# A pipelined attention kernel: squares taken an iteration ahead, one product, two PSUM banks and GpSimd's halves in another order

## The chip, the cores and the metric

The kernel runs on one core of a Trainium2 chip. The metric is the device time of one execution in microseconds. The engines named here are TensorE (PE: matmuls and transposes), ScalarE (ACT), VectorE (DVE), GpSimd (POOL) and SyncE (SP, which only issues DMAs). Each works through its own instructions in the order in which they are written; semaphores are all that ties one engine to another.

## What is computed

For 16 batches of 256 tokens and 256 channels: a conditioned RMS norm, then a transformer layer with a conditioned layer norm, 16 rotary heads of 16 channels, and a GELU feed-forward with 1024 hidden channels. Cut to what matters here:

```python
def _L0_cond_ref(x, c, w_proj, b_proj, rms_weight):   # per batch
    inv = rsqrt(mean(x * x, -1) + 1e-6)               # the squares
    return x * inv * rms_weight * (1.0 + scale) + shift

h = layer_norm(x) * (1 + scale1) + shift1             # affine on ScalarE
q, k, v = heads(h @ wq + bq), heads(h @ wk + bk), heads(h @ wv + bv)
q, k = rotary(q), rotary(k)                           # 256 x 16 per head
attn = softmax(q @ k.T / 4)
x = x + (attn @ v) @ wo + bo
x = x + gelu(norm2(x) @ w1 + b1) @ w2 + b2
```

## The kernel before

Everything stays in float32; where accuracy asks for it, an operand is split in an upper half (a cast to `fp32r`, on ScalarE or VectorE) and a lower half (original less upper, on GpSimd), and three matmuls take the place of one.

**Stages.** `pipeline` (L211 and around) runs an iteration function on every engine for b = -3 to 15. Iteration b holds, all at once: the attention of batch b (scores, exp, product with values), the stacking and the maxima of batch s = b+1, the projection to q, k and v and the rotary step of batch f = b+2, the norms of batch l = b+3, and the output projection of batch b-2. Iterations 4 to 11 are a hardware loop; the others are written out. A feed-forward over all batches follows. So "iteration 9" is one pass of the attention loop, and its length is what the chain below decides.

**TensorE.** An iteration is eight slots, `attend(0)` to `attend(7)`, with other work between them. Slot p computes the scores of head pair p of batch b into PSUM `s2` (`scores`), the scores for the maxima of batch s into PSUM `s1` (`scores_for_max`), and in some slots `mix`, the product of the probabilities of four heads with the values, into `po`. There is one `s2` and one `s1`: `scores(p)` waits for exp p-1 (`exped`), `scores_for_max(p)` for VectorE's maximum p-1 (`maxed`). `mix(b, g)` runs in slot 2g+2, and group 3 of batch b-1 in slot 0 of iteration b. Between slots stand: `stack` (transposes of `tok` into two banks; units u = 1 of batch s after slots 0 and 1, u = 0 of batch f after slots 5 and 6), `maxima_t` and `rows_ab`, the two q/k projections, the v projection, and at the end `project_out` and `x_t` (the transposes of the normed tokens).

**Banks.** Three PSUM banks `mb0` to `mb2` are shared by 16 uses an iteration. The table `USES` deals them, and `bank_free` makes TensorE wait until the last use of the same bank was read. `U_STK0` is uses 10 to 13 (the four halves of stack 0), `U_WO` is 14 (output projection), `U_XT` is 15 (`x_t`).

**ScalarE.** In its order: exp 0, `mix_out` (L585, `po` to `oT`) of group 3, the casts of stack (1, t=0) (L596), exp 1, the casts of stack (1, t=1), the squares of batch l (L664), exp 2, `maxima_row` (L620), `on_upper` (L614), exp 3, `mix_out` 0, `hi(f, 0)` (L605, L606: the upper halves of tile 0 into `tok`), exp 4, `maxima_row`, `hi(f, 1)`, exp 5, `mix_out` 1, the casts of stack (0, t=0), exp 6, casts of stack (0, t=1), exp 7, `mix_out` 2, the affine (L710).

**GpSimd.** Among its work: `inverse_rms` (L420, L423) on the squares; then for the two token tiles of batch f, `add(t)` (L457: the sum of the two rotary products, which ScalarE's `hi(f, t)` waits for) and `lower(t)` (L493, L494: lower halves into `tok`, which wait for `hi(f, t)` and which TensorE's stack 0 waits for).

**VectorE.** Eight maxima (L817) and between them the cast of `hf`, `invert` (L837, the reciprocal of the sums, which come by DMA from `oT`), the RMS scale (L865, L870), `rotate` (L826, L828), the values (L887), the statistics and the residual (L844).

**SyncE.** Per iteration `put_mixed` of groups 2 and 3 of batch b-1 (L321, and L324 for the sums), the maxima to the stacks, `get_mixed`, the load of batch b+4 (L298), `put_rsum`, `get_rsum`, the maxima of the next batch, `put_mixed` of groups 0 and 1.

Of the kernel before, what the change touches and what calls it, by code (L numbers as in the profile page):

```python
# [66 lines left out]
def build(nc, x_in, cond, cond_t, mask, wproj_t, rows48, vecs, bias_row, rope, ident_in,  # L67
          wqkv_in, wo_in, ada1_in, ada2_in, w1_in, w2_in, out):
    with ExitStack() as ctx:
# [138 lines left out]
        def wait(eng, s, value):  # L208

            if not isinstance(value, int) or value > 0:  # L210
                eng.wait_ge(s, value)  # L211
# [12 lines left out]
        def live(b):  # L224
            return not isinstance(b, int) or 0 <= b < NB
# [22 lines left out]
        def by(s, per, n):  # L248
            return lambda batch: (s, batch * per + n)
# [6 lines left out]
                (0, 1, by(v_ready, 1, 1)),  # L256
                (1, 2, by(stk_ready[0], 4, 1)), (2, 2, by(stk_ready[0], 4, 2)),
                (0, 2, by(stk_ready[0], 4, 3)), (1, 2, by(stk_ready[0], 4, 4)),
                (2, -2, by(x2_ready, 1, 1)), (1, 3, by(h_f, 1, 1))]
        (U_STK1, U_MT1, U_AB, U_QK, U_MT0, U_V, U_STK0, U_WO, U_XT) = (  # L260
            (0, 1, 2, 3), 4, 5, (6, 7), 8, 9, (10, 11, 12, 13), 14, 15)

# [19 lines left out]
        def _(sp):  # L282
# [14 lines left out]
            def load_x(b, par):  # L297
                sp.dma_start(X[:, bass.ds(b * NT, NT), :],  # L298
                             x_in[bass.ds(b * SEQ, SEQ), :].rearrange("(t p) n -> p t n", p=P)).then_inc(x_loaded[par], 16)
# [46 lines left out]
                        sp.dma_start(rbc[:, c, :], rows.to_broadcast([8, HD, SEQ])).then_inc(rsum_in, 16)  # L346

            def iteration(b, par, hb):
                put_mixed(b - 1, 1 - par, 1)
                if live(b):  # L350
                    wait(sp, mrow_ready, 2 * b + 2)
                    maxima_to_stacks(par, 1)
                get_mixed(b - 1, 1 - par, 0)
                get_mixed(b - 1, 1 - par, 1)
                if live(b) and live(b + 4):
                    wait(sp, x_loaded[par], (hb + 2) * 16)
                    load_x(b + 4, par)
                put_rsum(b - 1, 1 - par)
                get_rsum(b - 1, 1 - par)
                if live(b + 1):  # L360
                    wait(sp, mrow_ready, 2 * b + 3)
                    maxima_to_stacks(1 - par, 0)
                put_mixed(b, par, 0)
# [20 lines left out]
        def _(pool):  # L384
# [29 lines left out]
            def iteration(b, par, hb):  # L414
# [60 lines left out]
                if last(b + 1):  # L475
                    for k in range(KD):
                        pool.wait_ge(act_setup, 4 + k)
                        g.tensor_tensor(w1[:, 1, k], w1_raw[:, k], w1[:, 0, k].bitcast(F32), ALU.subtract).then_inc(pool_setup, 1)
                add(0)
                add(1)  # L480
                if first(b):

                    for n, (w, raw) in enumerate(((wqkv[:], wqkv_raw), (wo[:], wo_raw))):
                        pool.wait_ge(act_setup, n + 1)
                        g.tensor_tensor(w[:, 1], raw, w[:, 0].bitcast(F32), ALU.subtract).then_inc(pool_setup, 1)

                def lower(t):

                    if live(f):
# [4 lines left out]
                        g.tensor_tensor(slots[:, 1, :, 2, :], src[:, 1],  # L494
                                        slots[:, 1, :, 1, :].bitcast(F32), ALU.subtract).then_inc(tok_ready, 1)

                lower(0)
                lower(1)
                if live(l):
                    wait(pool, mv_ready, l + 1)  # L500
                    g.tensor_tensor(var2[:], mv[:, :, 1], eps_ln[:], ALU.add).then_inc(rstd_s, 1)
                    wait(pool, rstd_s, l + 1)
                    wait(pool, xh_ready, l)
                    g.tensor_tensor(rstd[:], var2[:], neg_half[:], ALU.pow).then_inc(rstd_ready, 1)
# [62 lines left out]
        def _(act):  # L567
# [16 lines left out]
                        wait(act, sums_in, 16 * QUADS * (b - 1))  # L584
                    nc.scalar.copy(oT[:, par, g, :], po[:, 0:SEQ]).then_inc(ot_ready, 1)  # L585

            def stack(n, par, u, t):

                if live(n):
                    for h in range(2):  # L590
                        w = 2 * t + h
                        src = bank((U_STK0, U_STK1)[u][w])[:].rearrange("p (a i n) -> p a i n", a=2, i=4)
                        wait(act, tq_done[u], 4 * n + w + 1)
                        wait(act, s2_done, 8 * (n - 2) + 4 * (u + 1))
                        c = t * P + h * STK
                        nc.scalar.copy(stk[:, :, par, 4 * u:4 * u + 4, c:c + STK], src).then_inc(stk_ready[u], 1)  # L596
# [19 lines left out]
            def maxima_row(n, u):  # L616
                if live(n):
                    wait(act, mt_done, 2 * n + u + 1)
                    wait(act, max_in[u], 32 * n)
                    nc.scalar.copy(mrow[32 * u:32 * u + 8, :], bank((U_MT0, U_MT1)[u])[32 * u:32 * u + 8, 0:SEQ]).then_inc(mrow_ready, 1)  # L620

            def affine2(n, src):

# [27 lines left out]
            def iteration(b, par, hb):  # L651
                f, s, l = b + 2, b + 1, b + 3
                if isinstance(b, int) and b == 0:
                    act.wait_ge(w2_split, 1)
                exp(b, 0)
                mix_out(b - 1, 1 - par, 3)
                stack(s, 1 - par, 1, 0)
                exp(b, 1)
                stack(s, 1 - par, 1, 1)
                if live(l):  # L660
                    wait(act, x_loaded[1 - par], (hb + 2 + par) * 16)
                    wait(act, rin_ready, l)
                    for t in range(NT):
                        q = nc.scalar.activation(sq_junk[:, t, :], X[:, bass.ds(l * NT + t, 1), :].rearrange("p o n -> p (o n)"),  # L664
                                                 ACT.Square, scale=1.0 / float(np.sqrt(D)), accum_out=ss[:, t:t + 1])
                    q.then_inc(squared, 1)
                if first(b):

                    act.wait_ge(ld["wqkv"], 16)
# [13 lines left out]
                    affine2(0, x2_bank0)  # L683
                exp(b, 3)
                mix_out(b, par, 0)
                hi(f, 0)
                if last(b + 1):
                    act.wait_ge(ld["w1"], 16)
# [40 lines left out]
        def _(dve):  # L729
# [116 lines left out]
            def iteration(b, par, hb):  # L846
# [67 lines left out]
                if first(b):  # L914
                    setup_rest()
                maxima(s, 7)
                residual(b - 2)

            def h2_upper(n, par):

# [61 lines left out]
        def _(pe):  # L982
# [159 lines left out]
            def iteration(b, par, hb):  # L1142
                f, s, l, odd = b + 2, b + 1, b + 3, 1 - par

                def attend(p):
                    scores(b, par, p)
                    scores_for_max(s, odd, p)
                    if p == 0:
                        mix(b - 1, odd, 3)
                    elif p % 2 == 0:  # L1150
                        mix(b, par, p // 2 - 1)
                    if last(b) and p >= 5 and p < 7:
                        pe.wait_ge(pool_setup, 4)
                        ff1(0, 0, p - 5)

                attend(0)
                stack(b, s, 1, 0)
                attend(1)
                stack(b, s, 1, 1)
                if last(b):  # L1160
                    x2_t(0, x2_bank0)
                attend(2)
                maxima_t(b, b, 1)
                rows_ab(b, l)
                project_qk(b, f, par, 0)
                attend(3)
                project_qk(b, f, par, 1)
                attend(4)
                maxima_t(b, s, 0)
                project_v(b, s, odd)  # L1170
                attend(5)
                stack(b, f, 0, 0)
                attend(6)
                stack(b, f, 0, 1)
                attend(7)
                project_out(b, b - 2)
                x_t(b, l)
                if last(b):
                    x2_t(1, mb[1])
# [113 lines left out]
```

## Time and profile before

| | |
|---|---|
| Median of 3 runs | 617.5 us (617.46 to 619.82) |
| The profiled execution: its time | 619.0 us |
| The profiled execution: its span | 617.2 us |
| TensorE matmuls busy | 553.4 us, 90% |
| VectorE busy | 402.1 us, 65% |
| ScalarE busy | 375.2 us, 61% |
| GpSimd busy | 361.1 us, 59% |
| Granted TensorE clock, mean | 0.958 |

The profiled execution's time is 1.8 us over its span; that difference lies outside the span. The attention loop stretches from about 50 to 415 us, the feed-forward from there to the end. Rows of the trace in time give a start, a duration, the engine, the line and the tiles; a bracket gives the time for which the engine stood idle just before and what released it. Rows that merge several instructions (x8) have as duration the time from the first's start to the last's end, so a wait inside such a group lengthens it without a bracket.

### The profile page before, as it was taken

Reading aid. Unit: us, or ns where it says so; the run is one execution under the profiler, and the core shown is the slowest. Engines: PE = TensorE matmul, PEld = TensorE weight load, DVE = VectorE, ACT = ScalarE, POOL = GpSimd, SP = SyncE. Lnnn points to the kernel's source line nnn. Section 1 sums busy time; section 2 is a strip of 40 time slices with the busy share of each in tenths; the row PEclk is TensorE's granted clock in tenths of the full one; section 3 lists DMA queues with packets and bytes.
Section 4 is the critical chain, followed back from the end, with each engine's and each line's share of the span. In section 5 each row is a group of like instructions: output and inputs, shape, how many; then the busy total and the mean of one; then the engine's idle time right before and its main releaser. Section 6 shows DMA issues by size and latency. Waiting matters only on the chain.

```text
span 617.2 us, 15256 instructions
## 1 busy us (share of the span) xinstructions
PE 553.4 (90%) x5469; PEld 452.8 (73%) x5469; DVE 402.1 (65%) x684; ACT 375.2 (61%) x698; POOL 361.1 (59%) x451
## 2 busy tenths in 40 slices
PE   4458899899999999999999998786999999999997
PEld 4236666676677667667766765466999999999997
DVE  6566787788778778777877865524434565665541
ACT  5133677888897888889788877543343343333331
POOL 3363655557555755755575562326777777767764
PEclk9985699999999999999999998876999999999999
DMA  8300011122112112211211211111000000000011
GB/s 272 122 1 1 3 37 54 56 82 79 53 59 72 58 48 80 78 48 58 71 53 54 72 56 43 48 55 53 19 18 19 35 17 17 22 29 17 17 36 35
DMA packets 34894, 31.55 MB, mean 51 GB/s; under 512 B 7266, under 2 KB 33522, under 8 KB 34852
## 3 DMA queue, kind: packets, MB, share of 16 engines
q1 hardware_dynamic: 34852, 30.99, 15.5%
q8 instruction: 26, 0.43, 0.3%
q14 instruction: 16, 0.13, 0.1%
HBM read 17.61 MB, written 12.85 MB: 49 GB/s over the span
## 4 chain that ended last, share of the span: by engine, by line
PE 75%; ACT 7%; DVE 6%; issue 6%; POOL 4%; DMA 1%; SPq 0%; DVEq 0%; ACTq 0%; POOLq 0%
PE mb L984 32%; PE s L984 25%; PE po L984 10%; ACT prob L573 4%; PE mb L1073 3%; ACT stk L596 2%; PE mb L1083 2%; DVE nmax L817 2%; POOL qk L457 1%; PE mb L1138 1%; DMA prob<-in_ada 1%; DVE rot L828 1%; PE mb L1187 1%; DVE rot L826 1%; POOL tok L494 1%
## 5 line engine op out<-in xcount | busy, mean ns | idle before, releaser
L817 DVE TENSOR_REDUCE nmax<-s 128x4 f32<-128x1024 f32 x128 | 156.0, 1219 | 43.8 <-PE s L984 43.7
L573 ACT ACTIVATE prob<-s 128x1024 f32<-128x1024 f32 x128 | 132.5, 1035 | 26.7 <-PE s L984 26.2
L984 PE MATMUL s<-stk 64*128 64x256 f32 x1024 | 107.3, 319 | 15.7 <-ACT prob L573 12.0
L984 PE MATMUL s<-hT,tok 128*128 128x256 f32 x768 | 106.9, 290 | 3.2 <-ACT qk L639 3.2
L984 PEld LDWEIGHTS s<-stk 64*128 64x128 f32 x1024 | 74.6, 194 | 43.5 <-issue 16.0
L984 PE MATMUL mb<-w,stk 128*128 128x256 f32 x768 | 101.9, 282 | 2.1 <-POOL stk L534 2.1
L984 PEld LDWEIGHTS s<-hT,tok 128*128 128x128 f32 x768 | 99.3, 196 | 4.4 <-issue 4.4
L984 PEld LDWEIGHTS mb<-w,stk 128*128 128x128 f32 x768 | 96.2, 190 | 2.6 <-POOL stk L534 2.6
L984 PE MATMUL mb<-wqkv,hT 128*128 128x512 f32 (+1 forms) x384 | 80.2, 351 | 0.0
L596 ACT CAST stk<-mb 128x512 fp32r<-128x512 f32 x128 | 69.2, 597 | 17.4 <-PE mb L1073 16.6
L984 PE MATMUL po<-prob,val 128*32 128x256 f32 x1024 | 70.7, 395 | 0.0
L984 PEld LDWEIGHTS mb<-wqkv,hT 128*128 128x128 f32 x384 | 60.0, 192 | 9.2 <-issue 0.4
L639 ACT ACTIVATE qk<-s,vec 128x256 f32<-128x256 f32 x64 | 26.8, 473 | 63.8 <-PE s L984 63.8
L433 POOL TENSOR_TENSOR hT<-hf,hT 128x512 fp32r<-128x512 f32 x16 | 20.4, 1277 | 75.8 <-DVE hT L853 75.8
L457 POOL TENSOR_TENSOR qk<-rot 128x512 f32<-128x512 f32 x32 | 43.1, 1346 | 36.2 <-DVE rot L828 36.2
L950 DVE CAST stk<-rot 128x512 fp32r<-128x512 f32 x32 | 35.1, 1100 | 37.1 <-ACT rot L639 37.1
L534 POOL TENSOR_TENSOR stk<-qk,stk 128x512 fp32r<-128x512 f32 x32 | 41.5, 1299 | 27.1 <-DVE stk L950 27.1
L639 ACT ACTIVATE rot<-s,vec 128x256 f32<-128x256 f32 x64 | 26.8, 475 | 36.2 <-PE s L984 36.2
L534 POOL TENSOR_TENSOR stk<-rot,stk 128x512 fp32r<-128x512 f32 x32 | 41.4, 1295 | 11.3 <-DVE stk L950 11.3
L1073 PE MATMUL mb<-ident,tok 64*128 64x64 f32 x896 | 44.9, 239 | 0.0
L984 PEld LDWEIGHTS po<-prob,val 128*32 128x32 f32 x1024 | 27.1, 111 | 20.6 <-issue 1.9
L605 ACT CAST tok<-qk 128x512 fp32r<-128x512 f32 x32 | 19.8, 620 | 34.2 <-POOL qk L457 33.6
(137 smaller groups left out, 821.1 us busy)
## 6 DMA issues: line engine op xcount, KB each, us to landing
mixed<-oT SPq DMA_DIRECT2D x32, 256.0 KB, 2.2
X<-in_x SPq DMA_DIRECT2D x16, 256.0 KB, 3.5
on<-mixed SPq DMA_DIRECT2D x32, 128.0 KB
rbc<-rsums SPq DMA_DIRECT2D x32, 128.0 KB
out<-rot SPq DMA_DIRECT2D x16, 256.0 KB, 2.1
prob<-in_ada SPq DMA_DIRECT2D x2, 512.0 KB, 5.8
oT<-in_w SPq DMA_DIRECT2D x1, 1024.0 KB, 9.3
w_raw<-in_w SPq DMA_DIRECT2D x1, 1024.0 KB, 7.3
```

Of the source, the lines that this page charges most:

```text
L433: g.tensor_tensor(hT[:, par, 1], hf[:], hT[:, par, 0].bitcast(F32), ALU.subtract).then_inc(hT_ready, 1)
L457: g.tensor_tensor(qk[:, t, :], rot[:, t, 0, :], rot[:, t, 1, :], ALU.add).then_inc(summed, 1)
L534: g.tensor_tensor(g_l[:, par, m, :], g_f[i], g_h[:, par, m, :].bitcast(F32), ALU.subtract).then_inc(g_ready, 1)
L573: nc.scalar.activation(prob[:, (p // 2) % 2, 2 * (p % 2):2 * (p % 2) + 2].rearrange("p j t n -> p (j t n)"), s2[:].rearrange("p j t n -> p ...
L596: nc.scalar.copy(stk[:, :, par, 4 * u:4 * u + 4, c:c + STK], src).then_inc(stk_ready[u], 1)
L605: nc.scalar.copy(slots[:, 0, :, 1:3, :], src[:, 0].to_broadcast([P, NH, 2, HD]))
L639: a = nc.scalar.activation(g_f[i][:, u, :], ff_bank(m), ACT.Gelu, bias=vec[:, V_F1 + m:V_F1 + m + 1])
L817: v.tensor_reduce(dst[:, 8 * u:8 * u + 2, :, i:i + 1], s1[:], AX.X, ALU.max, negate=True).then_inc(maxed, 1)
L950: v.tensor_copy(g_h[:, par, 2 * i:2 * i + 2, :], g_f[i]).then_inc(g_hi, 1)
L984: return nc.tensor.matmul(o, lhs, rhs, start=start, stop=stop, skip_group_check=True)
L1073: a = nc.tensor.transpose(bank(halves[h])[:, c:c + STK], src[r, 4 * u + i, :].bitcast(F32), ident[r, r])
L1083: a = nc.tensor.transpose(bank(k)[:, t * P:(t + 1) * P], nmax[:, u, t, :], ident[:])
```

## The change

Five things move; no arithmetic is added or taken away.

1. **Squares.** The squares of batch b+4 are taken in iteration b behind exp 3 and `mix_out` 0, ahead of `hi(f, 0)`. They were those of batch b+3, ahead of exp 2. The load of batch b+4 goes to the head of SyncE's iteration.
2. **Product slot.** `mix(b-1, 3)` moves from slot 0 to slot 1. On ScalarE its `mix_out` moves from behind exp 0 to behind exp 1, and the casts of stack (1, t=0) are split: one half behind exp 0, one behind exp 1.
3. **Banks.** `U_WO` takes bank 1 and `U_XT` bank 2; they had 2 and 1.
4. **Lower halves.** GpSimd runs add 0, lower 0, add 1, lower 1; it ran add 0, add 1, lower 0, lower 1.
5. The last iteration names its bank for `project_out` and `residual` by hand.

```diff
-                (2, -2, by(x2_ready, 1, 1)), (1, 3, by(h_f, 1, 1))]
+                (1, -2, by(x2_ready, 1, 1)), (2, 3, by(h_f, 1, 1))]
...
             def iteration(b, par, hb):
+                if live(b) and live(b + 4):
+                    wait(sp, x_loaded[par], (hb + 2) * 16)
+                    load_x(b + 4, par)
                 put_mixed(b - 1, 1 - par, 1)
...
-                if live(b) and live(b + 4):
-                    wait(sp, x_loaded[par], (hb + 2) * 16)
-                    load_x(b + 4, par)
...
-                add(0)
-                add(1)
...
+                add(0)
                 lower(0)
+                add(1)
                 lower(1)
...
+            def square(n, loaded, count):
+                if live(n):
+                    wait(act, loaded, count)
+                    wait(act, rin_ready, n)
+                    for t in range(NT):
+                        q = nc.scalar.activation(sq_junk[:, t, :], X[:, bass.ds(n * NT + t, 1), :].rearrange("p o n -> p (o n)"),
+                                                 ACT.Square, scale=1.0 / float(np.sqrt(D)), accum_out=ss[:, t:t + 1])
+                    q.then_inc(squared, 1)
...
                 exp(b, 0)
+                stack(s, 1 - par, 1, 0, 0)
+                exp(b, 1)
+                stack(s, 1 - par, 1, 0, 1)
                 mix_out(b - 1, 1 - par, 3)
-                stack(s, 1 - par, 1, 0)
-                exp(b, 1)
                 stack(s, 1 - par, 1, 1)
...
                 mix_out(b, par, 0)
+                square(b + 4, x_loaded[par], (hb + 3) * 16)
                 hi(f, 0)
...
-                residual(b - 2)
+                residual(b - 2, mb[2] if last(b) else None)
...
-                    if p == 0:
+                    if p == 1:
                         mix(b - 1, odd, 3)
-                    elif p % 2 == 0:
+                    elif p and p % 2 == 0:
                         mix(b, par, p // 2 - 1)
...
-                project_out(b, b - 2)
+                project_out(b, b - 2, mb[2] if last(b) else None)
```

**GpSimd, the two token tiles of an iteration.** The lines are `add` (qk<-rot) and `lower` (tok<-qk,tok); a bracket names the semaphores that an instruction waits for. Before:

```order
L457 TENSOR_TENSOR qk<-rot 128x512 [waits hi_ready,rotated]
...
L457 TENSOR_TENSOR qk<-rot 128x512 [waits hi_ready]
L493 TENSOR_TENSOR tok<-qk,tok 128x16x16 [waits hi_ready]
L494 TENSOR_TENSOR tok<-qk,tok 128x16x16
L493 TENSOR_TENSOR tok<-qk,tok 128x16x16 [waits hi_ready]
```

And now:

```order
L457 TENSOR_TENSOR qk<-rot 128x512 [waits hi_ready,rotated]
L485 TENSOR_TENSOR tok<-qk,tok 128x16x16 [waits hi_ready]
L486 TENSOR_TENSOR tok<-qk,tok 128x16x16
...
L457 TENSOR_TENSOR qk<-rot 128x512 [waits hi_ready]
L485 TENSOR_TENSOR tok<-qk,tok 128x16x16 [waits hi_ready]
```

The second sum, on which ScalarE's `hi(f, 1)` waits, now stands behind the lower halves of tile 0, which themselves wait for `hi(f, 0)`.

**ScalarE, from exp 0 to exp 5** (prob<-s is an exp, oT<-po a `mix_out`, stk<-mb casts of a stack, tok<-qk the two casts of `hi`). Before:

```order
L573 ACTIVATE prob<-s 128x1024
L585 COPY oT<-po 128x256
L596 CAST stk<-mb 128x2x4x64 x2
L573 ACTIVATE prob<-s 128x1024
L596 CAST stk<-mb 128x2x4x64 x2
L664 ACTIVATE sq_junk,ss<-X 128x256 x2
L573 ACTIVATE prob<-s 128x1024
L620 CAST mrow<-mb 8x256
```

And now:

```order
L573 ACTIVATE prob<-s 128x1024
L596 CAST stk<-mb 128x2x4x64
L573 ACTIVATE prob<-s 128x1024
L596 CAST stk<-mb 128x2x4x64
L585 COPY oT<-po 128x256
L596 CAST stk<-mb 128x2x4x64 x2
L573 ACTIVATE prob<-s 128x1024
...
L585 COPY oT<-po 128x256
L628 ACTIVATE sq_junk,ss<-X 128x256 x2
L605 CAST tok<-qk 128x16x32
```

`mix_out` and half of the casts went behind exp 1, and the squares from ahead of exp 2 to ahead of `hi(f, 0)`. From there on the order is as it was: exp 4, the row of maxima, `hi(f, 1)`, exp 5.

**TensorE, the end of an iteration** (slot 7, the output projection, `x_t`, slot 0 of the next). Before:

```order
L984 MATMUL s1<-stk 128x256 [waits maxed]
L984 MATMUL s1<-stk 128x256 x3
L984 MATMUL mb2<-wo,onT 128x256 [waits stk_ready0,ont_ready]
L984 MATMUL mb2<-wo,onT 128x256 x11
L1138 MATMUL mb1<-ident,xh 128x128 [waits stk_ready0,xh_ready]
L1138 MATMUL mb1<-ident,xh 128x128 x3
```

And now:

```order
L991 MATMUL s1<-stk 128x256 [waits maxed]
L991 MATMUL s1<-stk 128x256 x3
L991 MATMUL mb1<-wo,onT 128x256 [waits stk_ready0,ont_ready]
L991 MATMUL mb1<-wo,onT 128x256 x11
L1145 MATMUL mb2<-ident,xh 128x128 [waits stk_ready0,xh_ready]
L1145 MATMUL mb2<-ident,xh 128x128 x3
```

The rows read alike but for the bank. Bank 1 was last written by the fourth half of stack 0 (use 13), bank 2 by the second half (use 11). So the output projection, which waited for the cast of use 11, now waits for that of use 13, and `x_t` the other way round.

## Rows read from the trace of the kernel before

**Rows 1.** Busy time by engine, five loop iterations: busy us (x instructions), granted clock, DMA share
```profile
150.00:250.00 100.00, 94.18 (x1136) 68.67 (x1137) 78.95 (x126) 84.83 (x156) 59.18 (x87) 1.00 0.20 64
```

**Rows 2.** TensorE in time, iteration 9: start, us, line, out<-in, [idle before <-releaser]
```profile
264.70 0.74 PE L984 MATMUL s<-stk 64*128 64x256 f32 x8
265.37 1.07 PE L984 MATMUL po<-prob,val 128*32 128x256 f32 x16
...
267.91 0.30 PE L984 MATMUL mb<-ident_r,tok 64*128 64x64 f32 x2 [0.23 <-ACT stk L596]
...
269.24 0.74 PE L984 MATMUL s<-stk 64*128 64x256 f32 x8 [0.55 <-ACT prob L573]
...
279.36 0.73 PE L984 MATMUL s<-stk 64*128 64x256 f32 x8
280.41 0.30 PE L984 MATMUL mb<-ident_r,tok 64*128 64x64 f32 x2 [0.32 <-POOL tok L494]
...
280.98 1.06 PE L984 MATMUL s<-stk 64*128 64x256 f32 x8
...
283.57 0.71 PE L984 MATMUL s<-stk 64*128 64x256 f32 x8
284.21 1.69 PE L984 MATMUL mb<-wo,onT 128*128 128x256 f32 x12
...
286.27 0.73 PE L984 MATMUL s<-stk 64*128 64x256 f32 x8
```

**Rows 3.** ScalarE in time, iteration 9, columns as in rows 2
```profile
265.87 1.02 ACT L573 ACTIVATE prob<-s 128x1024 f32<-128x1024 f32 x1
...
270.00 0.46 ACT L664 ACTIVATE sq_junk<-X 128x256 f32 x1
...
276.36 0.62 ACT L605 CAST tok<-qk 128x512 fp32r<-128x512 f32 x1 [1.39 <-POOL qk L457]
...
277.40 1.02 ACT L573 ACTIVATE prob<-s 128x1024 f32<-128x1024 f32 x1
...
278.68 0.62 ACT L605 CAST tok<-qk 128x512 fp32r<-128x512 f32 x1
...
279.90 1.03 ACT L573 ACTIVATE prob<-s 128x1024 f32<-128x1024 f32 x1
...
282.15 1.04 ACT L573 ACTIVATE prob<-s 128x1024 f32<-128x1024 f32 x1
```

**Rows 4.** GpSimd in time, iteration 9
```profile
275.04 1.29 POOL L457 TENSOR_TENSOR qk<-rot 128x512 f32<-128x512 f32 x1 [0.77 <-DVE rot L828]
...
278.61 0.75 POOL L493 TENSOR_TENSOR tok<-qk,tok 128x256 fp32r<-128x256 f32 x1
...
280.01 0.73 POOL L493 TENSOR_TENSOR tok<-qk,tok 128x256 fp32r<-128x256 f32 x1
```

**Rows 5.** SyncE's DMA issues in time, iteration 9
```profile
267.18 0.36 SPq L321 DMA_DIRECT2D mixed<-oT  x1
```

**Rows 6.** SyncE's DMA issues in time, iteration 15
```profile
415.79 0.36 SPq L321 DMA_DIRECT2D mixed<-oT  x1
```

**Rows 7.** VectorE in time: iteration 9
```profile
272.17 0.87 DVE L865 SCALAR_TENSOR_TENSOR X<-X,rin,mb 128x256 f32 x2 [0.66 <-POOL rin L423]
```

**Rows 8.** VectorE in time: iteration 15
```profile
418.43 0.35 DVE L837 RECIPROCAL rsum<-sums 128x32 f32<-128x32 f32 x1 [2.47 <-DMA sums<-oT]
```

**Rows 9.** TensorE in time: end of iteration 0, which projects nothing out
```profile
91.80 0.63 PE L1138 MATMUL mb<-ident,xh 128*128 128x128 f32 x4 [0.72 <-ACT stk L596]
```

**Rows 10.** GpSimd in time, ahead of the loop (iteration -2)
```profile
40.21 3.24 POOL L457 TENSOR_TENSOR qk<-rot 128x512 f32<-128x512 f32 x1 [0.37 <-DVE rot L828]
```

**Rows 11.** Busy time by engine where the loop ends
```profile
380.00:400.00 20.00, 15.51 (x144) 9.89 (x144) 9.32 (x15) 11.16 (x16) 7.44 (x6) 0.87 0.17 56
```

**Rows 12.** TensorE in time, in the stretch of rows 11
```profile
381.00 1.22 PE L984 MATMUL s<-stk 64*128 64x256 f32 x8 [2.20 <-DMA stk<-mrow]
382.15 1.93 PE L984 MATMUL po<-prob,val 128*32 128x256 f32 x16
```

More of the change, by code:

```diff
@@ L478, in iteration @@
                         g.tensor_tensor(w1[:, 1, k], w1_raw[:, k], w1[:, 0, k].bitcast(F32), ALU.subtract).then_inc(pool_setup, 1)
-                add(0)
-                add(1)
[L481 to L485, printed above, removed]
                 def lower(t):
@@ L495, in lower @@
                                         slots[:, 1, :, 1, :].bitcast(F32), ALU.subtract).then_inc(tok_ready, 1)
+                add(0)
                 lower(0)
+                add(1)
                 lower(1)
+                if first(b):
+                    for n, (w, raw) in enumerate(((wqkv[:], wqkv_raw), (wo[:], wo_raw))):
+                        pool.wait_ge(act_setup, n + 1)
+                        g.tensor_tensor(w[:, 1], raw, w[:, 0].bitcast(F32), ALU.subtract).then_inc(pool_setup, 1)
                 if live(l):
@@ L585, in mix_out, with stack @@
                     nc.scalar.copy(oT[:, par, g, :], po[:, 0:SEQ]).then_inc(ot_ready, 1)
-            def stack(n, par, u, t):
+            def stack(n, par, u, t, half=None):
                 if live(n):
-                    for h in range(2):
+                    for h in range(2) if half is None else (half,):
                         w = 2 * t + h
@@ L655, in iteration @@
                 exp(b, 0)
+                stack(s, 1 - par, 1, 0, 0)
+                exp(b, 1)
+                stack(s, 1 - par, 1, 0, 1)
                 mix_out(b - 1, 1 - par, 3)
-                stack(s, 1 - par, 1, 0)
-                exp(b, 1)
                 stack(s, 1 - par, 1, 1)
[L660 to L666, printed above, removed]
+                if first(b):
+                    square(0, x_loaded[0], 16)
                 if first(b):
```

## The prediction, made before the changed kernel ran

> **What bounds the kernel now.** I read first the busy time by engine, then the engines in time through one loop iteration, then the waits inside it. The stretch from 150 to 250 us [rows 1] has TensorE at matmuls for 94.18 of 100 us at a granted clock of 1.00; the next engine, ScalarE, has 84.83. So TensorE bounds the loop, but ScalarE is near enough to bound single places. Iteration 9 lasts from slot 0 at 264.70 to the next slot 0 at 286.27, 21.57 us [rows 2]. TensorE shows three brackets in it: 0.23 us for a cast ahead of stack (1, t=1), 0.55 us for exp 1 ahead of slot 2, 0.32 us for GpSimd's lower halves ahead of stack (0, t=0). A fourth wait hides inside slot 6: its eight matmuls took 1.06 us where slot 0's took 0.74, so 0.32 us for VectorE's maximum. Together 1.4 us an iteration; that is all there is to win, and the rest, some 20.2 us, is TensorE's own work.
>
> **The squares.** On ScalarE they stood between the casts of stack (1, t=1) and exp 2. The exp behind them started 0.8 us after the first square at 270.00 [rows 3], so they cost 0.8 us there. TensorE needs exp 2 only for slot 3, far behind, so the place they leave gives TensorE nothing by itself. Their new place, ahead of `hi(f, 0)`, has 1.39 us of idle [rows 3] in which ScalarE waits for GpSimd's sum: 0.8 fits in, cost nothing. If the cover went, it would be 0.8 us on the chain below; 0.6 us of slack is left. What they feed comes early: VectorE's scale waited 0.66 us for GpSimd's `rin` [rows 7], and that wait goes. The load at the head of SyncE's queue is a 0.4 us issue ahead of waits that end later; cost nothing.
>
> **The product's slot.** What is late in the head of an iteration is ScalarE: the affine must end before exp 0. Exp 0 runs from 265.87 to 266.89 [rows 3], slot 1 can start at 266.94. Before, TensorE filled that time with the product (1.0 us) and a stack. Now it has slot 0 (to 265.37), the stack (0.6, to 266.0) and then 0.9 us of nothing. Slot 1 at 266.94, product behind it at 267.6 to 268.6, stack (1, t=1) to 269.2, slot 2 at 269.2. Before it was 269.24 [rows 2]. The waits of 0.23 and 0.55 us are gone, one of 0.9 us has come: gain 0.0.
> It moves `mix_out` 3 as well. ScalarE: exp 0 to 266.9, half a cast pair (0.5), exp 1 some 0.55 us behind the start of slot 1 (as exp 5 at 279.90 stands 0.54 behind slot 5 at 279.36 [rows 2, 3]), so at 267.5, a half cast at 268.4, `mix_out` 268.9 to 269.3. SyncE issued the `mixed` DMA at 267.18 [rows 5]; now 269.3. Queued behind it are the two DMAs of the sums, and VectorE's reciprocal waits for these, with the scale and the rotary step queued behind the reciprocal. In iteration 15, where nothing hides it, the reciprocal at 418.43 started 2.64 us after the `mixed` issue at 415.79 [rows 6, 8]. So it starts at 271.95, takes 0.3, and the scale starts at about 272.3 against 272.17 [rows 7]. The squares' gain of 0.66 us is spent; the rotary step comes 0.15 us later. Bounds: 0 if the DMAs take 0.2 us less, 0.7 if their issue meets the maxima's DMAs; I take 0.15.
>
> **The lower halves by tile.** Here lies the largest term. Before: add 0 from 275.04 to 276.33 [rows 4], `hi(f, 0)` on ScalarE from 276.36, exp 4 at 277.40, `hi(f, 1)` at 278.68, exp 5 at 279.90 [rows 3], slot 6 at 280.98 [rows 2]. GpSimd's add 1 ran beside `hi(f, 0)`. Now a chain has no such overlap, since add 1 stands behind lower 0, lower 0 waits for `hi(f, 0)`, `hi(f, 1)` waits for add 1, and exp 5 is queued behind `hi(f, 1)` on ScalarE:
> `hi(f, 0)` two casts, 1.13 (the next instruction follows after 1.04), to 277.5; lower 0, 1.40 (278.61 to 280.01 [rows 4]), to 278.9; add 1, 1.29, to 280.2; `hi(f, 1)` at 280.25, exp 5 1.04 later at 281.3, 1.03 long, to 282.3; slot 6 at 282.35. With the 0.15 from above 282.5, against 280.98: **slot 6 comes 1.55 us later**. TensorE has the stack done at 280.9 (it no longer waits 0.32 for GpSimd, as lower 0 is ready at 279.1) and stands for 1.6 us.
> The split inside slot 6 goes (0.3 us), as the maximum is long ready. Slot 7 stood 2.59 us behind slot 6; it needs exp 6, which stands 2.25 behind exp 5 [rows 3] and takes 1.04, so 282.5 - 1.05 + 3.3 = 284.8, where TensorE's own work also gives 284.8. Against 283.57: 1.24 late.
>
> **The banks.** The output projection started at 284.21 without a bracket [rows 2], as bank 2 had long been read. Now it waits for the second cast of stack (0, t=1). The price has a row: in iteration 0, which projects nothing out, `x_t` stood at this place with bank 1 and waited 0.72 us for that cast [rows 9]. So 0.72 more in every iteration with a projection. `x_t` no longer waits, but stands behind. The gain of the deal is that the stack in slot 0 no longer waits for the affine; the residual it waits for instead is read 0.9 us after the projection and stays hidden.
>
> **The sum.** Iterations 2 to 13 have both: 1.24 + 0.72 = 1.96 us, times 12, 23.5 us. Iterations 0 and 1 have the first only: 2.5 us. Iterations -2 and -1 have no exps, but the second tile's lower halves end later by the serial chain (1.13 + 1.4 instead of 1.4), about 1 us each: 2 us. Iterations 14 and 15 have no `hi`, and 14 no affine, so its head gains some 0.5. Sum: +27.5 us. Profiled execution 619.0 + 27.5 = 646.5; the median stands 1.5 us lower than that execution: **645 us**.
>
> **A rule beside it.** In iteration -2 GpSimd's sum took 3.24 us [rows 10] against 1.29 in the loop [rows 4], beside a long VectorE subtraction. The Trainium skill (SBUF — State Buffer, Who interferes with whom) says that a VectorE instruction with two SBUF inputs holds the port that GpSimd reads through, and that the second to issue is blocked until the first has finished. By that, lower 0 now meets this block in place of add 1, which adds about 0.7 us once and would make the sum 28.2; the row agrees with the rule, being 1.95 us too long.
>
> **The rivals.**
> (a) The granted clock falls in the loop. Between 380 and 400 us it is 0.87 on average [rows 11], so part of it at the lower level (1.2 in place of 2.4 GHz), after TensorE had stood 2.20 us for a DMA; a product took 1.93 us and a slot 1.22 [rows 12] in place of 1.07 and 0.74 [rows 2]. New stands of 1.6 and 0.9 us are shorter than that, against it; they come every iteration, next to small transposes, for it. If every iteration had a slot and a product at the lower level, (0.86 + 0.48) x 14 = 19 us more: 664 us.
> (b) Faster: the stands in the head and ahead of stack (0, t=0) vanish, and exp 5 isn't late. 0.23 + 0.55 + 0.32 = 1.1 us, 13 iterations, 14 us: 603 us. It needs `hi(f, 1)` to start before about 279, that is GpSimd's sum of tile 1 to be ready by then; only if `hi` and lower 0 took together under 1.2 us, where the rows give 2.5. Against it stands the code's order itself.
> (c) The chain holds, but its slack is larger than I read (add 0 starts up to 0.5 us earlier, as the scale no longer waits and the sums land early) and the bank's wait is partly taken up: about 1 us an iteration, 632 us.
> (d) The pieces cancel and nothing is seen: 617 us, if the late exp 5 only fills time that slot 6 waited anyway; but that was 0.3 us of 1.55.
>
> **Chances.** Forecast (637 to 655) 0.57, (a) 0.18, (c) 0.09, (d) 0.04, (b) 0.12. What this measurement can tell from no change is about 0.5%, 3 us. The range from 630 to 668 takes in the forecast, (c) in most, and (a) with both of its stands; it leaves out (b), (d) and a clock that falls for longer. Slower by over 0.5%: 0.84; within: 0.04; faster: 0.12.
>
> **What would show it.** In the profile after: a bracket of about 1.6 us ahead of slot 6, released by the exp; one of 0.9 ahead of slot 1, by exp 0; one of 0.7 ahead of the output projection, by the stack cast; no bracket for GpSimd ahead of stack (0, t=0); `hi(f, 1)` with an idle ahead of it that ends with GpSimd's sum; the reciprocal released by the DMA of the sums; an iteration of 23.5 us. The forecast is wrong if exp 5 starts within 1 us of slot 5, or if granted clock under 1.00 shows between 110 and 380 us.

## The result

The changed kernel takes 650.3 us (649.6 to 653.6), the kernel before 618.2 us: ratio 1.053, 95% interval 1.048 to 1.057. The forecast was 645 us, within 630 to 668. Its profiled execution has a span of 647.8 us, 30.6 more than before.

TensorE in time in the changed kernel, columns as in rows 2: from the second half of slot 4 of iteration 8 (275.32 us) over slot 6 (281.57) and slot 7 to slot 0 (287.23) and slot 1 of the next:

```profile
275.32 0.50 PE L991 MATMUL s<-stk 64*128 64x256 f32 x4 [0.28 <-DVE nmax L824]
...
281.57 0.74 PE L991 MATMUL s<-stk 64*128 64x256 f32 x8 [1.80 <-ACT prob L573]
...
283.83 0.72 PE L991 MATMUL s<-stk 64*128 64x256 f32 x8
285.18 1.68 PE L991 MATMUL mb<-wo,onT 128*128 128x256 f32 x12 [0.63 <-ACT stk L596]
286.70 0.60 PE L1145 MATMUL mb<-ident,xh 128*128 128x128 f32 x4
287.23 0.74 PE L991 MATMUL s<-stk 64*128 64x256 f32 x8
...
289.55 0.74 PE L991 MATMUL s<-stk 64*128 64x256 f32 x8 [0.88 <-ACT prob L573]
```

The three brackets that the prediction named are there: 1.80 us for the exp ahead of slot 6, 0.63 us for the stack's cast ahead of the output projection, 0.88 us for exp 0 ahead of slot 1. Those of [rows 2] for the cast (0.23), exp 1 (0.55) and GpSimd (0.32) are gone. From this slot 0 back to the one before, 263.69, are 23.54 us, where [rows 2] have 21.57. (Even and odd iterations differ a little in either kernel; like is compared with like further down.)

The next three show where the lateness is made. ScalarE of the changed kernel in time:

```profile
299.23 0.62 ACT L605 CAST tok<-qk 128x512 fp32r<-128x512 f32 x1 [0.91 <-POOL qk L457]
...
303.15 0.62 ACT L605 CAST tok<-qk 128x512 fp32r<-128x512 f32 x1 [1.61 <-POOL qk L457]
303.67 0.61 ACT L606 CAST tok<-qk 128x512 fp32r<-128x512 f32 x1
304.19 1.02 ACT L573 ACTIVATE prob<-s 128x1024 f32<-128x1024 f32 x1
```

GpSimd of the same kernel:

```profile
297.92 1.27 POOL L457 TENSOR_TENSOR qk<-rot 128x512 f32<-128x512 f32 x1 [1.49 <-DVE rot L835]
300.44 0.74 POOL L485 TENSOR_TENSOR tok<-qk,tok 128x256 fp32r<-128x256 f32 x1 [1.25 <-ACT tok L606]
301.14 0.74 POOL L486 TENSOR_TENSOR tok<-qk,tok 128x256 fp32r<-128x256 f32 x1
301.83 1.28 POOL L457 TENSOR_TENSOR qk<-rot 128x512 f32<-128x512 f32 x1
```

VectorE of the same kernel:

```profile
294.75 0.35 DVE L844 RECIPROCAL rsum<-sums 128x32 f32<-128x32 f32 x1 [0.95 <-DMA sums<-oT]
295.05 0.87 DVE L872 SCALAR_TENSOR_TENSOR X<-X,rin,mb 128x256 f32 x2
```

This is the chain word for word: sum 0 at 297.92, upper halves at 299.23, lower halves from 300.44 (GpSimd idle 1.25 us for them), sum 1 only at 301.83, the upper halves of tile 1 at 303.15 (ScalarE idle 1.61 us), and exp 5, whose scores were long there, at 304.19. Counted from slot 0, exp 5 starts at 16.96 us; in [rows 2, 3] it was 15.20.

One thing stands in the profile that the forecast's sum did not hold. Busy time by engine between 110 and 380 us, columns as in rows 1, of the kernel before:

```profile
110.00:380.00 270.00, 253.63 (x3005) 184.04 (x2998) 210.18 (x326) 227.05 (x409) 157.25 (x229) 1.00 0.19 62
```

And of the changed kernel:

```profile
110.00:380.00 270.00, 229.40 (x2691) 167.53 (x2689) 192.84 (x307) 202.35 (x367) 145.36 (x214) 0.97 0.18 57
```

The granted clock fell from 1.00 to 0.97: in six short stretches between 85 and 390 us TensorE was at the lower of its two levels. Five of the six begin behind the stand ahead of slot 6 (here 1.66 to 1.78 us); the sixth, in iteration 2, behind two stands of 0.65 and 0.75 us on either side of slot 0. Of iterations 6 to 11 those without such a stretch take 23.5 to 23.7 us and the one with it 25.1; iteration 2, which holds two, takes 25.7.

### The profile page after: what moved, and what is told of

Read it like the earlier page. It is cut to its first block, busy times and chain, and to the rows that moved or that the text cites. A ratio compares the mean times of both kernels' runs of the same rounds, so it can differ in the third digit from the quotient of the medians.

```text
span 647.8 us, 15247 instructions
## 1 busy us (share of the span) xinstructions
PE 551.0 (85%) x5469; PEld 452.3 (70%) x5469; DVE 402.7 (62%) x684; ACT 374.1 (58%) x698; POOL 359.2 (55%) x451
## 4 chain that ended last, share of the span: by engine, by line
PE 48%; issue 15%; POOL 12%; ACT 10%; DVE 7%; DMA 4%; SPq 2%; ACTq 1%; DVEq 0%; POOLq 0%
PE mb L991 21%; PE s L991 18%; POOL qk L457 6%; PE po L991 5%; ACT prob L573 5%; DMA sums<-oT 3%; POOL tok L486 2%; ACT stk L596 2%; PE mb L1080 2%; DVE rot L835 2%; DVE X L872 1%; DVE rot L833 1%; POOL tok L485 1%; PE mb L1145 1%; SPq L324 1%
## 5 line engine op out<-in xcount | busy, mean ns | idle before, releaser
L991 PE MATMUL s<-stk 64*128 64x256 f32 x1024 | 105.1, 319 | 49.1 <-ACT prob L573 41.8
L596 ACT CAST stk<-mb 128x512 fp32r<-128x512 f32 x128 | 70.3, 592 | 21.1 <-PE mb L1080 21.0
L991 PE MATMUL po<-prob,val 128*32 128x256 f32 x1024 | 75.0, 414 | 0.0
L457 POOL TENSOR_TENSOR qk<-rot 128x512 f32<-128x512 f32 x32 | 41.0, 1280 | 29.9 <-DVE rot L835 29.9
L485 POOL TENSOR_TENSOR tok<-qk,tok 128x256 fp32r<-128x256 f32 x32 | 24.3, 760 | 40.0 <-ACT tok L606 40.0
```

Source lines behind the costliest of these rows:

```text
L457: g.tensor_tensor(qk[:, t, :], rot[:, t, 0, :], rot[:, t, 1, :], ALU.add).then_inc(summed, 1)
L485: g.tensor_tensor(slots[:, 0, :, 3, :], src[:, 0], slots[:, 0, :, 1, :].bitcast(F32), ALU.subtract)
L991: return nc.tensor.matmul(o, lhs, rhs, start=start, stop=stop, skip_group_check=True)
```

## Experiments: which part costs what

The period named below is the median distance from one slot 0 to the next over iterations 1 to 12, read from TensorE's rows in time. It was 21.57 us before and is 23.6 in the changed kernel. Low stretches are those at the lower clock level between 85 and 390 us.

The median hides that even and odd iterations differ by about 0.1 us, and not in the same direction in every kernel. To price a part, compare even with even and odd with odd. These are the lengths of iterations 6 to 11 that hold no low stretch:

| kernel | even, us | odd, us |
|---|---|---|
| before | 21.65 | 21.57 |
| before, squares ahead | 21.47 | 21.37 |
| before, GpSimd's new order | 22.73 | 22.66 |
| changed, order and banks undone | 21.77 | 21.92 |
| changed, order undone | 22.47 | 22.63 |
| changed, banks undone | none | 23.00 |
| changed | 23.54 | 23.70 |

**GpSimd's order undone.**

```diff
                 add(0)
-                lower(0)
                 add(1)
+                lower(0)
                 lower(1)
```

> The changed kernel with GpSimd's old order (add 0, add 1, lower 0, lower 1); squares, product slot and banks stay changed. Theory (the serial chain sum, upper halves, lower halves, second sum, second upper halves, exp 5 is the largest part): slot 6 is on time again, the 1.8 us wait for the exp ahead of it goes, some 1.3 us in each of 14 iterations; the 0.9 us ahead of slot 1 and the 0.65 us ahead of the output projection stay. 650 - 19 = 631 us. Rival (the bank's wait and the late product carry most of the loss): not more than 7 us come back, 643 us or more.

Measured: 625.6 us, ratio 1.012 (1.009 to 1.014); period 22.47, no low stretch but one at the head of the loop. 24.7 us came back, more than the 19 expected and the whole of the loss but 7. By the table the order itself is 1.07 us an iteration, some 15 us in 14 iterations; most of the rest goes with the low stretches of the changed kernel.

**The banks undone.**

```diff
-                (1, -2, by(x2_ready, 1, 1)), (2, 3, by(h_f, 1, 1))]
+                (2, -2, by(x2_ready, 1, 1)), (1, 3, by(h_f, 1, 1))]
```

> The changed kernel with the old banks for the output projection (2) and the transposes of the normed tokens (1). Theory: the bracket ahead of the output projection goes, 0.65 us in 12 iterations, and the stack behind slot 0 now waits for the affine (which ends 1.4 us after slot 0 starts), but that wait is hidden in the 0.9 us that slot 1 stands for exp 0 anyway: 650 - 8 = 642 us. Rival (what the new deal was good for, the stack no longer waiting for the affine, has a worth of its own): the wait moves and 650 stays.

Measured: 651.5 us, ratio 1.054 (1.048 to 1.059): nothing came back, though the mechanism is as the theory has it. TensorE in time:

```profile
238.38 1.69 PE L991 MATMUL mb<-wo,onT 128*128 128x256 f32 x12
239.91 0.60 PE L1145 MATMUL mb<-ident,xh 128*128 128x128 f32 x4
240.44 0.74 PE L991 MATMUL s<-stk 64*128 64x256 f32 x8
241.93 0.30 PE L991 MATMUL mb<-ident_r,tok 64*128 64x64 f32 x2 [0.76 <-ACT hf L717]
242.03 0.68 PE L1080 MATMUL mb<-ident,tok 64*128 64x64 f32 x14
242.76 0.74 PE L991 MATMUL s<-stk 64*128 64x256 f32 x8
```

The projection waits for nothing, the stack waits 0.76 us for the affine, and slot 1 starts 2.32 us after slot 0, as in the changed kernel (289.55 - 287.23). Undisturbed odd iterations take 23.00 us against 23.70, so 0.70 less, near the 0.65 of the theory. But there are now eleven low stretches, and iterations with one take mostly 24.0 us or more: what the bank gave back, the clock took.

**Both undone** (the two edits above together).

> The changed kernel with GpSimd's old order and the old banks: squares ahead and the product in slot 1 are left. If the parts add up, 650 - 19 - 8 = 623 us, and what is left over 618 is the later reciprocal (0.35 us in 13 iterations). Rival (the parts overlap in one chain, so undoing both gives back less than their sum): 630 us.

Measured: 620.6 us, ratio 1.0024 (1.0006 to 1.0043); period 21.77. So the banks cost 0.70 us an iteration with GpSimd's old order (22.47 - 21.77) and 0.70 with the new one (23.70 - 23.00), and the new order 1.08 us with the old banks (23.00 - 21.92) and 1.07 with the new ones. In times they do not add up (24.7 and 0 back alone, 29.7 together); in undisturbed iterations they do: 1.08 + 0.70 = 1.78, and 23.70 - 21.92 is the same.

**GpSimd's new order alone in the kernel before.**

> The kernel before with GpSimd's new order alone (add 0, lower 0, add 1, lower 1). Theory: 1.24 us in 14 iterations and 2 us ahead of the loop, 618 + 19 = 637 us, with a bracket of about 1.5 us ahead of slot 6 that the exp ends. Rival (the chain is only late because the late product delays VectorE's rotary step): at most 5 us, 623.

Measured: 651.3 us, ratio 1.051 (1.046 to 1.055). This one part gives as large a loss as the whole change. TensorE in time:

```profile
254.09 0.64 PE L1073 MATMUL mb<-ident,tok 64*128 64x64 f32 x14
256.52 0.74 PE L984 MATMUL s<-stk 64*128 64x256 f32 x8 [1.79 <-ACT prob L573]
257.19 1.62 PE L984 MATMUL po<-prob,val 128*32 128x256 f32 x16
258.74 0.42 PE L984 MATMUL mb<-ident_r,tok 64*128 64x64 f32 x2
258.98 1.01 PE L1073 MATMUL mb<-ident,tok 64*128 64x64 f32 x14
259.74 1.20 PE L984 MATMUL s<-stk 64*128 64x256 f32 x8
```

Behind the 1.79 us stand the product took 1.62 us and slot 7 1.20 us, where [rows 2] have 1.07 and 0.71: the lower clock level. Two of iterations 1 to 12 took 22.7 us, 1.08 more than the same ones before, where the theory had 1.24; one took 23.1 and the other nine 24.0 us and more. There are ten low stretches, all in those ten longer iterations. The time is 14 us over the 637 that the chain alone was expected to give.

**Exp 5 ahead of the upper halves of tile 1, in the changed kernel.**

```diff
-                hi(f, 1)
                 exp(b, 5)
+                hi(f, 1)
```

> The changed kernel with ScalarE's order turned at one place: exp 5 ahead of the upper halves of tile 1. Theory: exp 5 no longer stands behind GpSimd's second sum, so slot 6 comes about 1.5 us sooner; but the lower halves of tile 1 are still late, so stack (0, t=1) behind slot 6 waits about 0.9 us for GpSimd. Net 0.6 us in 14 iterations: 642 us. Rival (only the queueing of exp 5 behind the upper halves matters, GpSimd's own lateness nothing): slot 6 and stack both on time, 632 us.

Measured: 637.5 us, ratio 1.032 (1.027 to 1.036); period 23.08, and no low stretch at all. The stand ahead of slot 6 is cut into pieces of 0.38 us and less; TensorE in time:

```profile
270.97 0.73 PE L991 MATMUL s<-stk 64*128 64x256 f32 x8
...
272.59 1.06 PE L991 MATMUL s<-stk 64*128 64x256 f32 x8 [0.38 <-ACT prob L573]
273.89 1.07 PE L991 MATMUL po<-prob,val 128*32 128x256 f32 x16 [0.23 <-ACT oT L585]
```

Of the 12.8 us gained, 0.5 us an iteration (some 7 us) is the shorter period, near the 0.6 of the theory; the rest goes with the six low stretches, which the theory did not count. `hi(f, 1)` in front of exp 5 is thus only a part: with exp 5 first its followers on ScalarE, `mix_out` 1 among them, are late instead.

**The stand filled with work.** The kernel with GpSimd's new order alone, and ten matmuls that nothing needs:

```diff
                 stack(b, f, 0, 0)
+                if live(b) and live(f):
+                    bank_free(pe, b, U_STK0[2])
+                    for _ in range(10):
+                        mm(mb[0][:, 0:SEQ], ones_r[:], brow_r[:, 0:SEQ])
                 attend(6)
```

> The kernel before with GpSimd's new order alone (as the run that gave 651 us), and ten matmuls of 128x256 (constants into bank 0, read by nobody) put into the place ahead of slot 6 where TensorE stands 1.8 us for exp 5: some 1.2 us of work that nothing waits for. Added work, nothing left out. Theory (10 of 13 iterations there were longer by 1.5 us because the granted clock fell for a short stretch behind that stand): the low stretches go, every iteration takes 22.7 us, 651 - 14 = 637 us, although TensorE does more work. Rival (the clock falls for the share of idle in the whole loop, or the long iterations have another cause): 651 us or more.

Measured: 636.9 us, ratio 1.030 (1.028 to 1.033), against 651.3 without the added work. Period 22.67, every iteration between 22.2 and 22.8, no low stretch. TensorE in time:

```profile
246.86 1.45 PE L984 MATMUL mb<-brow_r,ones_r 128*128 128x256 f32 x10
248.72 0.74 PE L984 MATMUL s<-stk 64*128 64x256 f32 x8 [0.40 <-ACT prob L573]
249.39 1.07 PE L984 MATMUL po<-prob,val 128*32 128x256 f32 x16
```

Its busy time by engine, columns as in rows 1:

```profile
110.00:380.00 270.00, 254.57 (x2969) 189.46 (x2968) 203.47 (x320) 214.26 (x392) 153.98 (x225) 1.00 0.19 59
```

And that of the kernel without the ten matmuls:

```profile
110.00:380.00 270.00, 239.57 (x2690) 173.02 (x2689) 192.75 (x307) 202.65 (x372) 145.96 (x214) 0.93 0.18 57
```

The granted clock is 1.00 with the filling and 0.93 without. So 14.4 us of the 33 that the new order costs alone are the clock's, set off by the stand; the serial chain itself is the other 19, the size that was forecast for it. The rival, the share of idle in the whole loop, is also refuted by the run with exp 5 first: its iterations of 23.08 and 23.22 us hold the same TensorE work as those of 22.7 us here, so more idle, and the clock did not fall.

**The squares alone in the kernel before.**

```diff
-                if live(l):
-                    wait(act, x_loaded[1 - par], (hb + 2 + par) * 16)
...
-                    q.then_inc(squared, 1)
+                if first(b):
+                    square(0, x_loaded[0], 16)
...
                 mix_out(b, par, 0)
+                square(b + 4, x_loaded[par], (hb + 3) * 16)
                 hi(f, 0)
```

On SyncE the load of batch b+4 goes to the head of the iteration, as in the change.

> The kernel before with the squares an iteration ahead (and the load at the head of SyncE's queue), nothing else. Theory: they cost nothing in their new place; VectorE's scale no longer waits 0.66 us for the inverse root, so the rotary step comes about 0.2 us sooner and slot 4's wait for the maximum shrinks by as much: 618 - 3 = 615 us. Rival (they sit on the chain of the sum and upper halves): +0.2 us or more per iteration, 621.

Measured: 616.5 us, ratio 0.9945 (0.992 to 0.997); period 21.38. The one part of the change that helps, by 0.2 us an iteration. The wait for the root shrank from 0.66 to 0.46 us, as VectorE in time shows:

```profile
268.48 0.34 DVE L843 RECIPROCAL rsum<-sums 128x32 f32<-128x32 f32 x1
269.29 0.87 DVE L871 SCALAR_TENSOR_TENSOR X<-X,rin,mb 128x256 f32 x2 [0.46 <-POOL rin L423]
```

It did not vanish, because GpSimd's own place for the root is the same: it stands behind three other instructions.

**The reciprocal later, with both parts undone.**

```diff
-                invert(b - 1)
...
                 maxima(s, 3)
+                invert(b - 1)
```

> The run with both undone (squares ahead, product in slot 1, old banks, GpSimd's old order), and VectorE's reciprocal of the sums behind the fourth maximum. Theory: what that run has over the squares-alone run, 21.77 against 21.38 us an iteration, is the reciprocal waiting for the sums' DMA, which the product in slot 1 made late; with it out of the way 21.4 us and 616 us. Rival (the product's slot costs by itself): 620.5 stays.

Measured: 611.0 us, ratio 0.991 (0.987 to 0.994); period 21.39 against 21.77. The period came out as expected (undisturbed 21.47 and 21.38, as with the squares alone), so the late product cost 0.30 us in an even and 0.54 in an odd iteration by way of the sums' DMA and the reciprocal. The time is 5 us better than expected, and that is not in the loop: its slot 0 of iteration 1 starts 2.2 us earlier than in the next run, and what follows the loop is shorter by as much. At the head the granted clock differs: between 70 and 93 us it is 0.91 here and 0.80 in the next run; between 380 and 450 us it is 0.90 and 0.88. Why the clock fell less often here was not followed up.

**The same move with the squares alone.**

> The kernel before with the squares an iteration ahead, and the reciprocal behind the fourth maximum. Theory: there the sums land in time, so moving the reciprocal takes only 0.3 us of VectorE work out of the way ahead of the rotary step and puts it behind: 616.5 us as with the squares alone, within 1 us.

Measured: 615.8 us, ratio 0.9945 (0.992 to 0.997), as without the move: where the sums land in time, the reciprocal's place is worth nothing.

**The affine behind exp 0.** The changed kernel with GpSimd's old order and with the affine moved, lines as they were but for the batch:

```diff
                 exp(b, 0)
+                if live(f):
+                    wait(act, xt_done, f + 1)
+                    wait(act, hT_ready, f)
...
+                    a.then_inc(h_f, 1)
                 stack(s, 1 - par, 1, 0, 0)
...
-                if live(l):
-                    wait(act, xt_done, l + 1)
-                    wait(act, hT_ready, l)
...
-                    a.then_inc(h_f, 1)
```

In `USES` the uses 1 to 8 have banks 1 and 2 exchanged, and uses 14 and 15 their old ones.

> GpSimd's old order, squares ahead, product in slot 1, ScalarE's affine moved behind exp 0 of the next iteration, and a third deal of the banks (output projection in the bank that is read early, stack (1, t=0) on banks 0 and 2, stack (1, t=1) on 1 and 0). Theory: exp 0 starts with its scores, slot 1 at 1.65 us after slot 0 in place of 2.25, slot 2 0.55 us sooner than before; but the reciprocal waits for the sums as now, so VectorE's rotary step is late against the projection and slot 4 waits: most of the gain is lost there, 613 us. Rival (the reciprocal's wait has cover): 608.

Measured: 620.7 us, ratio 1.004 (1.003 to 1.006); period 22.05. A miss, on the theory's 613 and the rival's 608 alike: even the small gain did not come.

The next run adds to it the move of the reciprocal shown above.

> As the run with the affine behind exp 0, and VectorE's reciprocal of the sums moved from behind the third maximum to behind the fourth, past the scale and the first rotary step. Theory: the wait for the sums' DMA is off VectorE's chain, the gain of 0.55 us ahead of slot 2 and of some 0.3 us in slot 4 stay: 605 us. Rival (slot 4 waits for something else, the maxima row's DMA or the maximum): no gain over the run without the move.

Measured: 622.3 us, ratio 1.005 (1.003 to 1.008); period 22.06, no gain. VectorE in time tells what it waited for in place of the sums:

```profile
271.06 1.23 DVE L824 TENSOR_REDUCE nmax<-s 128x4 f32<-128x1024 f32 x1 [0.69 <-PE s L991]
274.18 0.87 DVE L871 SCALAR_TENSOR_TENSOR X<-X,rin,mb 128x256 f32 x2 [1.89 <-POOL rin L423]
```

The root on GpSimd stood behind the lower halves of `hf`, the bias sum and the product with the reciprocals; with the affine later all of these are later. The next run takes the root out of that queue.

```diff
+                inverse_rms()
                 if live(f):
                     wait(pool, h_hi, f + 1)
...
                 scale_mixed(b - 2)
-                if not first(b):
-                    inverse_rms()
```

> As the run with the affine behind exp 0 and the reciprocal later, and GpSimd's inverse root moved to the head of its iteration, which the squares an iteration ahead allow. Theory: in the run before, VectorE's scale waited 1.9 us for the inverse root, because the affine and with it GpSimd's lower halves of hf come later; that put the rotary step 1 us late and cost 0.9 us ahead of slot 4's maxima and 0.6 ahead of stack (0, t=0). With the root first the rotary step waits for the projection alone: 1 us less in an iteration, 22.06 to 21.1, 622 - 12 = 610 us. Rival (GpSimd's sum is late for another reason): no change.

Measured: **606.0 us**, ratio 0.980 (0.978 to 0.984); period 20.92, where 21.1 was expected. This version beats both kernels, by some 2% against the kernel before. It is four moves together; the root first was tried in this version alone, where it is worth 16 us. TensorE in time:

```profile
257.91 0.74 PE L988 MATMUL s<-stk 64*128 64x256 f32 x8
...
259.61 0.86 PE L988 MATMUL s<-stk 64*128 64x256 f32 x8 [0.27 <-ACT prob L570]
...
268.47 0.79 PE L988 MATMUL s<-stk 64*128 64x256 f32 x8
```

Slot 1 starts 1.70 us after slot 0 (2.26 before), and slot 4 no longer holds a wait for the maximum. What is left in brackets is 0.27 us here and, in even iterations, 0.53 us for GpSimd ahead of stack (0, t=0); slot 6 still holds a wait inside, its eight matmuls taking 1.01 us.

## Why the prediction came out as it did

**Squares.** Cost nothing where they went: right, ScalarE still idles 0.91 us behind them. That they gain TensorE nothing by themselves was wrong by a little: alone they bring 0.2 us an iteration. The prediction's list of waits lacked the place for it. It found a wait hidden inside slot 6 and not the like one inside slot 4, of 1.03 - 0.74 = 0.29 us:

```profile
275.62 1.03 PE L984 MATMUL s<-stk 64*128 64x256 f32 x8
```

There TensorE waits for VectorE's maximum, which stands behind the first rotary step, and so the rotary step's start counts. The wait for `rin`, which was to go, shrank to 0.46 us with the squares alone. In the change that gain is spent by the late reciprocal, as the prediction said.

**Product slot.** "The waits of 0.23 and 0.55 us are gone, one of 0.9 us has come: gain 0.0" is confirmed: 0.88, and slot 2 at 4.58 us after slot 0 in place of 4.54. The rotary step's delay was priced at 0.15 us and is 0.35: the reciprocal started 7.52 us behind slot 0, 0.27 later than worked out, because the `mixed` issue came at 4.67 instead of 4.6 and the sums took 2.85 us from it instead of the 2.64 of [rows 6, 8]. The mechanism was right, the term came out at more than twice its size. In the table above the late product costs 0.30 us in even and 0.55 in odd iterations (order and banks undone, against squares ahead).

**Lower halves.** Slot 6 was to come 1.55 us late and slot 7 1.24. Slot 6 of iteration 8 stands 17.88 us behind slot 0, slot 7 20.14; in [rows 2] it was 16.28 and 18.87, so 1.60 and 1.27 late (against the even iteration 8 of the kernel before slot 7 is 1.20 late). The 1.24 held 0.15 for the late rotary step; without it, 1.09 was the order's own term, and measured are 1.07 to 1.08 us, alone and in both deals of the banks. This step was right in mechanism and size.

**Banks.** Priced at 0.72, measured 0.63 as a bracket and 0.70 in the length of an undisturbed iteration. That the deal brings nothing in return is confirmed by the stack that waits 0.76 us for the affine in the cover of slot 1's wait.

**The sum.** Worked out: 1.96 us an iteration. The undisturbed iteration is longer by 1.89 us (even) and 2.13 (odd), 2.01 in the mean: 1.08 for the order, 0.70 for the banks, 0.42 for the late product, less 0.19 for the squares. That it lies so near 1.96 is in part luck, as the late product was priced too low and the gain of the squares left out. For the whole span the forecast was 27.5 us and the profiles grew by 30.6:

| stretch | forecast | measured |
|---|---|---|
| up to slot 0 of iteration 1 (92.73, now 95.63) | +3.2 | +2.9 |
| iterations 1 to 12 (258.16 us, now 287.30) | +22.8 | +29.1 |
| from slot 0 of iteration 13 to the end (266.31, now 264.87) | +1.5 | -1.4 |

**The step that failed** is the choice to leave the clock out of the sum, as rival (a) with a price of its own in all 14 iterations. The argument against it was that stands of 1.6 us are shorter than the 2.20 us of [rows 12]. The stand was 1.8 us, and the clock fell behind it in some iterations and not in others. Against the undisturbed lengths, iterations 1, 2, 4 and 9 are longer by 0.8, 2.3, 1.3 and 1.4 us, 5.8 us in all (an estimate, as iterations 1 and 2 have no undisturbed like); that is nearly the whole of the 6.3 by which the middle row misses. The price of one fall, 0.86 + 0.48 = 1.34 us, was well read from [rows 12]; how often it falls, none or fourteen times, was wrong both ways. The prediction's last sentence calls the forecast wrong if granted clock under 1.00 shows between 110 and 380 us, and it shows.

The number held all the same, by luck in two things. The clock fell in four of the twelve iterations only; in the kernel before with the new order alone it fell in ten and cost 14 us. And from iteration 13 on, where both kernels run the same 2173 matmuls, the mean granted clock was 0.97 in the changed kernel and 0.95 in the one before, which probably is why that stretch got shorter and not longer. No run isolates the second.

**The rule on the port.** The prediction said that the lower halves of iteration -2 would meet the block that add 1 met in [rows 10]. They did. GpSimd of the changed kernel in time:

```profile
40.75 1.65 POOL L485 TENSOR_TENSOR tok<-qk,tok 128x256 fp32r<-128x256 f32 x1 [1.25 <-ACT tok L606]
```

And VectorE:

```profile
39.53 2.28 DVE L889 TENSOR_TENSOR w<-oT,w 128x2048 fp32r<-128x2048 f32 x1
```

An instruction of 0.72 to 0.74 us took 1.65; VectorE's ended at 41.81, 1.06 us after it had started. The Trainium skill (SBUF — State Buffer, Who interferes with whom) has a VectorE instruction with two SBUF inputs contend with a GpSimd one that reads SBUF, and the later one blocked until the earlier ends. By that it would take 1.06 + 0.72 = 1.78 us (an estimate), and the trace is within 0.13 us of it. So two engines can hold each other up with no semaphore between them. In the time it did not count: with it the two iterations ahead of iteration 0 were to cost 2.7 us, and slot 0 of iteration 0 moved from 71.22 to 72.42, by 1.2.

## What to carry to other kernels

When two tiles go through a loop between two engines (sum, upper half, lower half), running them tile by tile makes a chain of what was a pipeline: look at what the next tile's first step has queued behind it on the other engine, and what there is queued behind that. Splitting a change into its parts is needed even when the sum comes out right: of the five parts here one helps a little, three cost, one of them only by a side effect on another engine's queue, and the fifth only names a bank; and the part that helped opened a better version, together with other moves, once its result was used first on the next engine. Where parts do not add up in time, compare iterations of the same kind at the same granted clock; the rest may be the clock.

## What was not expected of the hardware

A stand of 1.7 to 1.8 us on TensorE, behind a slot and a small stack and once per iteration, sets off a short stretch at the lower clock level (a product up to 1.93 us in place of 1.07) in some or most iterations, mostly at 1.3 to 1.5 us each. Six stands of 0.2 to 0.9 us in an iteration, spread over it, did not (periods of 23.08 with granted clock 1.00). But two of them close together can. In the changed kernel with GpSimd's old order, at the head of the loop:

```profile
90.33 0.74 PE L991 MATMUL s<-stk 64*128 64x256 f32 x8 [0.85 <-ACT prob L573]
...
92.34 0.74 PE L991 MATMUL s<-stk 64*128 64x256 f32 x8 [0.76 <-ACT prob L573]
93.00 1.93 PE L991 MATMUL po<-prob,val 128*32 128x256 f32 x16
```

So the length of a single stand does not decide it. Adding 1.45 us of useless matmuls to the long stand made the kernel 14 us faster. The Trainium skill (TensorE: Matmul & The Clock Gate, Part 1) tells of a monitor that gates the clock by how busy the engine has lately been; these runs agree, with the numbers above. How often it happens depended on the kernel: six low stretches in the changed kernel, eleven with the old banks, whose undisturbed iteration is only 0.7 us shorter. Why the same stand sets it off in one iteration and not in the next stays open.
